# Layer normalisation moved from VectorE to ScalarE, two groups normalised earlier, and another split of the last chunk

### What does this kernel compute?

```python
for layer in (0, 1):
    sa, ca, ga, sb, cb, gb = modulation rows, one per batch
    h = layernorm(x) * (1 + ca) + sa
    x = x + ga * attention(h)          # layer 0: linear attention, with its own layernorm of h first
    h = layernorm(x) * (1 + cb) + sb   # layer 1: softmax attention
    x = x + gb * ffn(h)                # top 2 of 8 experts per token, 128 -> 512 -> 128, gelu
                                       # layer 0: layernorm(ffn + h) * ln_w + ln_b; layer 1: 2 shared experts besides
```

### What does the change do?

The three steps that apply mean and standard deviation (of x, of the inner norm, of x after attention) and that of the expert output leave VectorE for ScalarE: an `Identity` activation per tile with scale rstd and bias -mean*rstd (`normed`). GpSimd makes the bias with two more operations. VectorE multiplies and adds the modulation rows over a whole group in one instruction each. The copy of the high half in `split_h` becomes ScalarE's `high_h`. In layer 0 groups 2 and 3 get buffers of their own (in `yg` and in a free part of `w1`), and their normalisation stands before unit 0. The last chunk of three blocks becomes one of two and one of one. `PLAN` is written anew, the second matmul stage (`down`), `keep_y` and the chunk transposes are placed by it too. Cut to its core:

```diff
-SIZES = (1, 3, 4, 4, 4, 4, 3)
+SIZES = (1, 3, 4, 4, 4, 4, 2, 1)
...
-    (-4, 0, "b2_high, x_stats 0 0, late_rows, x_stats 0 1, x_rstd 0 0, gate_rows, late_sa, x_rstd 0 1, "
-            "late_mods, split_hi 0, split_hi 1, split_hi 2, rows_store0, modulate_tok 0 0, modulate_tok 0 1, "
-            "h_stats 0 0, h_stats 0 1, h_rstd 0 0, late_ca, h_rstd 0 1, normalise 0 0, normalise 0 1, "
...
-    (13, 2, "next_rows 1, next_weights 16, next_weights 17, x_rows 0 2, x_rows 0 3, gather 0 0 21, rank 0 1"),
-    (14, 2, "place 0 1, scatter 0 0 8"),
-    (18, 1, "invert 0 1, load_eid 0 1, scatter 0 0 12, indices 0 1, x_gblb 0 2, scatter 0 0 13, x_gblb 0 3"),
-    (20, 1, "gather 0 1 0"),
-    (20, 2, "gather 0 1 1, gather 0 1 2"),
-    (125, 2, "scatter 1 1 20"),
-    (127, 3, "scatter 1 1 21, scatter 1 1 22, y_load 1 2, y_load 1 3, combine 1 2, add_ffn 1 2, combine 1 3, "
-            "out_store 1 2, add_ffn 1 3, out_store 1 3"),
+    (-4, "b2_high, x_stats 0 0, late_rows, x_stats 0 1, x_rstd 0 0, gate_copy 0, late_sa, x_rstd 0 1, split_hi 0, "
+        "gate_sign 0, x_hat 0 0, split_hi 1, modulate_tok 0 0, x_hat 0 1, split_hi 2, gate_rows 0, h_stats 0 0, "
+        "rows_store0, late_mods, modulate_tok 0 1, h_rstd 0 0, x_stats 0 2, normalise 0 0, h_stats 0 1, "
...
+        "invert 0 0, load_eid 0 0, indices 0 0, x_gblb 0 0, next_weights 5, gather 0 0 0, next_weights 6, "
+        "next_weights 7, next_rows 0, x_gblb 0 1, turn_hn 0 2, gather 0 0 1, turn_hn 0 3, turned_hn 0 2, "
+        "gather 0 0 2, turned_hn 0 3, turn_x 0 0 0, keys 0 2, turned_x 0 0 0, split_hi 8, gather 0 0 3, "
+        "values 0 2, key_max 0 2, base 0 2, keys 0 3, gather 0 0 4, exp_keys 0 2, values 0 3, copy_v 0 2, "
+        "gather 0 0 5, split_hi 9, turn_keys 0 2, key_max 0 3, turn_x 0 0 1, split_hi 10, key_sums 0 2"),
...
+    (11, "keep_y 7, next_rows 1, rank 0 1, next_weights 16, next_weights 17, gather 0 0 21, turn_x 0 0 16, "
+        "route_weights 0 1, place 0 1, down 8, x_rows 0 2, x_rows 0 3, scatter 0 0 4, down 9, scatter 0 0 5"),
+    (15, "keep_y 11, invert 0 1, load_eid 0 1, indices 0 1, scatter 0 0 8, x_gblb 0 2, x_gblb 0 3, scatter 0 0 9, "
+        "turned_x 0 0 16, down 12, split_lo 17, scatter 0 0 10, turn_x 0 0 20"),
+    (18, "gather 0 1 0, down 15"),
+    (22, "gather 0 1 1, down 19, keep_y 19, gather 0 1 2, turned_x 0 1 0, down 20, scatter 0 0 16"),
+    (122, "down 120, scatter 1 1 18, down 121, keep_y 120, scatter 1 1 19, down 122, scatter 1 1 20"),
+    (123, "scatter 1 1 21, keep_y 122, down 123, scatter 1 1 22, shared_cols 123 3, shared_turn 3, shared_add 3, "
+        "y_load 1 2, y_load 1 3, combine 1 2, add_ffn 1 2, combine 1 3, out_store 1 2, add_ffn 1 3, out_store 1 3"),
...
+        own = 11 * TT
+        st6 += [flat(w1_free, D + n * own, [TT, 6]) for n in range(2)]
+        mv += [flat(w1_free, D + n * own + 6 * TT, [TT, 2]) for n in range(2)]
+        veps += [flat(w1_free, D + n * own + 8 * TT, [TT]) for n in range(2)]
+        rstd += [flat(w1_free, D + n * own + 9 * TT, [TT]) for n in range(2)]
+        shift += [flat(w1_free, D + n * own + 10 * TT, [TT]) for n in range(2)]
+        h_tok += [yg[:, p, 0, :, :] for p in range(2)]
+        hn += [yg[:, p, 1, :, :] for p in range(2)]
...
+        def home(l, g):
+            return g if l == 0 else g % 2
...
+                if n >= 2:
+                    pe.wait_ge(sem("hT"), nth(l, g) - 2)
...
+                if home(l, g) >= 2:
+                    pe.wait_ge(sem("x_at"), 1)
...
+            def normed(o, src, p):
+                for t in range(TT):
+                    last = S.activation(o[:, t, :], src[:, t, :], ACT.Identity, bias=shift[p][:, t:t + 1], scale=rstd[p][:, t:t + 1])
+                return last
+
+            def x_hat(l, g):
+                act.wait_ge(sem("x_rstd"), nth(l, g))
+                if g >= 2:
+                    act.wait_ge(sem("mod_cols"), 1)
+                normed(h_tok[g], X[:, tiles(g), :], g).then_inc(sem("x_hat"), 1)
+
+            def normalise(l, g):
+                n = home(l, g)
+                act.wait_ge(sem("x_rstd" if l else "h_rstd"), nth(l, g))
+                normed(hn[n], X[:, tiles(g), :] if l else h_tok[n], n).then_inc(sem("hn"), 1)
+
+            def x2_hat(l, g):
+                act.wait_ge(sem("x2_rstd"), nth(l, g))
+                normed(hn[g % 2], X[:, tiles(g), :], g % 2).then_inc(sem("x2_hat"), 1)
+
+            def z_hat(l, g):
+                z = yg[:, g % 2, 0, :, :]
+                act.wait_ge(sem("z_rstd"), nth(l, g))
+                normed(z, z, g % 2).then_inc(sem("z_hat"), 1)
+
+            def high_h(l, g):
+                act.wait_ge(sem("h2_tok"), nth(l, g))
+                if l:
+                    act.wait_ge(sem(f"x_rows0{g // 2}"), 32)
+                else:
+                    act.wait_ge(sem(f"rows_out{g // 2}"), 16)
+                S.activation(hsplit[:, g // 2, in_half(g), 0:D], hn[g % 2][:, :, :], ACT.Copy).then_inc(sem("h2_high"), 1)
 
...
-            def modulate(l, g, o, scale, shift, done):
-                p = g % 2
-                for t in range(TT):
-                    last = V.scalar_tensor_tensor(out=o[:, t:t + 1, :], in0=X[:, g * TT + t:g * TT + t + 1, :],
-                                                  scalar=mv[p][:, t, 0:1], in1=row(l, g, scale, t),
-                                                  op0=ALU.subtract, op1=ALU.mult)
-                link(last)
-                for t in range(TT):
-                    last = V.scalar_tensor_tensor(out=o[:, t:t + 1, :], in0=o[:, t:t + 1, :], scalar=rstd[p][:, t:t + 1],
-                                                  in1=row(l, g, shift, t), op0=ALU.mult, op1=ALU.add)
-                last.then_inc(sem(done), 1)
+                stats(lambda t: X[:, g * TT + t, :], home(l, g), "x_mv")
+
+            def modulate(l, g, h, scale, shift, done):
+                h = by_batch(h)
+                link(V.tensor_tensor(h, h, rowg(l, g, scale), ALU.mult))
+                V.tensor_tensor(h, h, rowg(l, g, shift), ALU.add).then_inc(sem(done), 1)
...
-            def normalise(l, g):
-                p = g % 2
-                if l:
-                    dve.wait_ge(sem("x_rstd"), nth(l, g))
-                else:
-                    dve.wait_ge(sem("h_rstd"), nth(l, g))
-                for t in range(TT):
-                    src = X[:, g * TT + t, :] if l else h_tok[p][:, t, :]
-                    last = V.tensor_scalar(hn[p][:, t, :], src, mv[p][:, t, 0:1], rstd[p][:, t:t + 1], ALU.subtract, ALU.mult)
-                last.then_inc(sem("hn"), 1)
...
-                link(V.tensor_copy(hi, hn[p][:, :, :]))
-                V.tensor_tensor(lo, hn[p][:, :, :], hi, ALU.subtract).then_inc(sem("h2_split"), 1)
+                V.tensor_tensor(lo, hn[g % 2][:, :, :], hi, ALU.subtract).then_inc(sem("h2_split"), 1)
...
+                    link(V.tensor_tensor(by_batch(z), by_batch(z), rowg(l, g, "gblw"), ALU.mult))
+                    V.tensor_tensor(X[:, tiles(g), :], z, X[:, tiles(g), :], ALU.add).then_inc(sem("x_ffn"), 1)
...
-                        p = g % 2
+                        p = home(l, g) if name in "xh" else g % 2
                         pool.wait_ge(sem(name + "_mv"), nth(l, g))
+                        O.tensor_tensor(shift[p][:, :], mv[p][:, :, 0], minus1[:, :], ALU.mult).then_inc(sem("pool_chain"), 1)
+                        chain[0] += 1
                         link(O.tensor_tensor(veps[p][:, :], mv[p][:, :, 1], eps[:, which, :], ALU.add))
-                        O.tensor_tensor(rstd[p][:, :], veps[p][:, :], neghalf[:, :], ALU.pow).then_inc(sem(name + "_rstd"), 1)
+                        link(O.tensor_tensor(rstd[p][:, :], veps[p][:, :], neghalf[:, :], ALU.pow))
+                        O.tensor_tensor(shift[p][:, :], shift[p][:, :], rstd[p][:, :], ALU.mult).then_inc(sem(name + "_rstd"), 1)
                 return step
```

More of the change, by code:

```diff
@@ L361, in build @@
         rstd = [sb(f"rstd{p}", [P, TT]) for p in range(2)]
+        shift = [sb(f"shift{p}", [P, TT]) for p in range(2)]
+        minus1 = sb("minus1", [P, TT])
         hn = [sb(f"hn{p}", [P, TT, D]) for p in range(2)]
@@ L560, in do, with unit_call @@
                     steps[name](*args)
+            def unit_call(name, u):
+                kind = "_" + units[u][0] if name == "down" else ""
+                do(name + kind, u, *units[u][1:])
             plan = {}
-            for u, place, calls in PLAN:
-                plan[(u, place)] = [(name, *map(int, args)) for name, *args in (c.split() for c in calls.split(", "))]
-            def at(u, place):
-                for call in plan.get((u, place), ()):
-                    do(*call)
-            do("setup")
-            last = len(units)
-            for u in range(min(u for u, _ in plan), max(u for u, _ in plan) + 1):
-                if 0 <= u + 2 < last and units[u + 2][0] == "block" and starts_chunk(units[u + 2][3]):
-                    do("turn_x", *units[u + 2][1:])
```

(135 more changed lines are left out.)

### What does the profiler show before the change?

The page is one execution under the profiler, slowest core; times in us unless marked ns, Lnnn a source line. Parts: engine busy times, 40 slices in busy tenths (PEclk is TensorE's granted clock), DMA queues, the critical chain, the costliest instruction groups (busy, mean ns, idle before and its releaser), DMA issues.

```text
span 493.5 us, 9851 instructions
## 1 busy us (share of the span) xinstructions
PE 349.9 (71%) x2994; PEld 281.8 (57%) x2994; DVE 254.0 (51%) x965; ACT 203.4 (41%) x565; POOL 227.7 (46%) x259
## 2 busy tenths in 40 slices
PE   6383405796986359579999877979787548878870
PEld 3262304695975348449984344969676236766640
DVE  4999978667471049342588973439450113021123
ACT  2143214653343205466853464645234124354430
POOL 8202038747265678713352584054564724453350
PEclk9688556999698879999999999999789969999995
DMA  8843373411441141110004211010411412112004
GB/s 241 299 165 124 109 219 86 150 60 39 96 154 38 39 139 31 44 17 23 17 23 121 52 35 39 0 40 16 79 33 34 113 43 71 39 29 33 23 33 133
DMA packets 28112, 37.97 MB, mean 77 GB/s; under 512 B 4520, under 2 KB 17288, under 8 KB 28064
## 3 DMA queue, kind: packets, MB, share of 16 engines
q1 hardware_dynamic: 22176, 25.18, 16.2%
q0 software_dynamic: 5888, 12.16, 10.4%
HBM read 28.08 MB, written 9.25 MB: 76 GB/s over the span
## 4 chain that ended last, share of the span: by engine, by line
PE 47%; DVE 13%; issue 11%; another core or an unknown queue 11%; ACT 8%; DMA 5%; POOL 2%; ACTq 1%; SPq 0%; POOLq 0%; DVEq 0%
PE pY L697 18%; PE pH L697 15%; PE pA L697 11%; ACT g L1109 4%; DMA xtok<-hrow 2%; PE pT L911 2%; DVE st L1146 1%; DVE ysb L1498 1%; PE pA L701 1%; POOL ytok L1620 1%; ACTq L1109 1%; DMA stage<-in_w 1%; POOL xrow L1612 1%; DMA yg<-ytok 1%
## 5 line engine op out<-in xcount | busy, mean ns | idle before, releaser
L1109 ACT ACTIVATE g<-pH,vecs 128x128 f32<-128x128 f32 x368 | 104.4, 374 | 155.5 <-PE pH L697 67.8
L1620 POOL DMA_INDIRECT ytok<-ysb,y_at x92 | 96.1, 1044 | 129.1 <-DVE ysb L1498 107.7
L1612 POOL DMA_INDIRECT xrow<-xtok,x_at x92 | 92.7, 1007 | 78.2 <-issue 25.5
L697 PE MATMUL pY<-w,g 128*128 x736 | 110.4, 295 | 15.9 <-DVE ysb L1498 6.9
L697 PEld LDWEIGHTS pY<-w,g 128*128 128x128 f32 x736 | 97.9, 203 | 23.6 <-issue 20.4
L697 PE MATMUL pH<-xsT,w 128*128 128x128 f16 x1104 | 88.1, 230 | 10.9 <-issue 5.3
L697 PEld LDWEIGHTS pH<-xsT,w 128*128 x1104 | 74.1, 103 | 20.8 <-issue 17.0
L1498 DVE TENSOR_SCALAR ysb<-pY,wt 128x128 f32<-128x128 f32 x92 | 26.3, 344 | 89.9 <-PE pY L697 58.7
L911 PE MATMUL pT<-ident,xrow 128*128 128x128 f16 x184 | 16.4, 233 | 30.0 <-DMA xrow<-xtok,x_at 27.5
L697 PE MATMUL pH<-xT,w 128*128 128x512 f16 x96 | 26.6, 387 | 12.6 <-ACT g L1109 9.9
L1117 ACT ACTIVATE g<-pH,vecs 128x512 f32<-128x512 f32 x32 | 22.1, 690 | 28.8 <-PE pH L697 17.8
(11 more groups left out here) (213 smaller groups left out, 540.6 us busy)
## 6 DMA issues: line engine op xcount, KB each, us to landing
stage<-in_w SPq DMA_DIRECT2D x18, 256.0 KB
w<-in_w SPq DMA_DIRECT2D x18, 256.0 KB, 6.4
yg<-ytok SPq DMA_DIRECT2D x16, 256.0 KB
rows<-rows_dram SPq DMA_DIRECT2D x2, 1536.0 KB, 8.2
rows<-rows_dram SPq DMA_DIRECT2D x2, 1280.0 KB, 6.4
xtok<-hrow SPq DMA_DIRECT2D x8, 260.0 KB, 6.8
xrow<-xtok,x_at POOLq DMA_INDIRECT x92
ytok<-ysb,y_at POOLq DMA_INDIRECT x92
```

What stands on the lines that cost most here:

```text
L697: return nc.tensor.matmul(o, w, x, start=start, stop=stop)
L1109: last = S.activation(tc(g32[:, u % GR, :], c), tc(pH[u % 2], c), ACT.Gelu, bias=vecs[:, bass.ds(e * FC + b1(l * NE, c), 1)], scale=1.0 / ...
L1612: O.indirect_dma_start(out=xrow[:, ck % 2 * CH + PLACE[i], :], out_offset=None, in_=xtok[l][h], in_offset=bass.IndirectOffsetOnAxis(ap=x_a ...
L1620: O.indirect_dma_start(out=ytok[l][h], out_offset=bass.IndirectOffsetOnAxis(ap=y_at[:, h, i:i + 1], axis=0), in_=ysb[:, ck % 2 * CH + PLAC ...
```

### How fast was the old version?

| | before |
|---|---|
| median of 3 runs | 500.31 us (499.73 to 502.03) |
| the profiled execution's own time | 495.25 us |
| its span | 493.5 us |
| PE busy | 349.9 us, 71% |
| VectorE (DVE) busy | 254.0 us, 51% |
| GpSimd (POOL) busy | 227.7 us, 46% |
| ScalarE (ACT) busy | 203.4 us, 41% |

### What happened to the run time?

The edit cost 4.8% of the run time.

| | before | after |
|---|---|---|
| median | 500.54 us (10 runs) | 526.89 us (10 runs, 520.40 to 534.59) |
| ratio | | 1.048, 95% interval 1.043 to 1.053 |
| the profiled execution's own time | 495.25 us | 526.17 us |
| its span | 493.5 us | 524.1 us |
| mean granted clock | 0.889 | 0.857 |

The change made the kernel 26 us slower. A kernel has a faster and a slower state; medians here are over all executions and ratios over the fast ones alone, so the two can differ a little. First the page of the changed kernel, part 1: span and busy time of each engine.

What follows compares the result with a forecast made beforehand. It took the early VectorE, GpSimd and PE chain, then PE except at half handovers, as the bounds. Start -6 and -2, handover -5, end -2, ScalarE norms +3 were summed to -12: 488 us, between 478 and 499.

Steps and rivals of the forecast that it cites:

- ScalarE's norms mostly hidden, 3 us: On ScalarE between the gelus PE waits for: about 100 norm tiles, up to 38 us, mostly hidden; 3 us charged.
- The forecast's other side: Norms on ScalarE delay a gelu in each dense stretch, a third of 38 us exposed, start not shortened: about 506 us; slower 0.12.
- Start: 6 us back, and 2 for fewer weight splits: First blocks, 75 to 100 us: 6 of PE's 8 idle us regained, plus 2 us for fewer weight splits ahead of block 0.
- Handover: 5 of 16 us back: Near 160 and 170 us: routing of layer 0's second half some three units earlier regains 5 us of 8.18 and 7.66 us stretches.
- End: 2 us: After the last block: a one-block last chunk takes two scatters of 0.96 us and their gaps off the chain, saving 2 us.

### Why was the prediction wrong?

The forecast was 488 us, 12 us faster; the kernel took 526.9 us, 26 us slower. Below, a run is a row of indirect DMAs that GpSimd issues one behind another, 0.3 us between them, and a break is three small idle operations on GpSimd, 3.2 us together. Units are the 124 numbered pieces of the expert layers.

- **Main cause: the new order of GpSimd's indirect DMAs.** The forecast treated the rewritten table of steps as a way to bring work forward, and priced only what it moves (norms, routing, scatters). It never asked what stands next to what on GpSimd: in its sum that effect is nothing, without a reason. This is the step that missed the direction. What it costs is seen in the changed kernel at unit 99: the matmuls for a gelu end at 444.81 us, a run of eight indirect DMAs ends at 448.78, and only at 450.50 does ScalarE start the gelu. With eight breaks put inside the long runs of gathers and scatters, and nothing else changed, the kernel fell from 525.2 to 501.8 us, the level of before; with four it was 510.1. With four breaks behind the runs instead of inside, it took 527.7 us. The two worst places are units 24 to 35 (+14.0 us) and 98 to 107 (+11.7 us), and four breaks took 10.1 and 13.2 us out of them, while breaks behind the runs left them as they were (58.8 and 31.7 us). With the normalisation put back on VectorE and the new order kept, the kernel still took 524.3 us.
- How much of this is the new order's own is less sure. The kernel before has long runs as well, and took 495.6 us with four breaks against 503.0 without. The changed kernel gained 15.1 us from four, so some 8 would be the new order's own, an estimate across chips; eight breaks in the old order were not measured. The changed kernel has more DMAs in runs of eight or longer (72 of 184, against 47 to 57 before, by how strictly the gap of 0.3 us is taken), but where they stand must count too, as some runs go with no silence. The early normalisation of groups 2 and 3 and the split of the last chunk were never tried alone.
- "ScalarE's norms mostly hidden, 3 us": wrong in size, the second cause. With the old order and the norms alone on ScalarE the kernel took 508.4 us against 495.1, so 13 us, uncertain by some 7 as the kernel before itself moved between sets of runs. The two causes do not add up to 26: eight breaks alone took back 23. The work itself was sized well: a tile takes 487 ns and not the gelu's 378 "or less", but tiles overlap, and the 96 of them keep ScalarE busy for 39.4 us, where the forecast had up to 38. What failed is the share taken as exposed. TensorE's transposes waited 28 us for normalised tiles instead of 15.5, while the second matmul stage's waits for gelus did not grow (6.4 us, 6.7 before). The forecast's other side, a third of 38 us exposed and 506 us in all, has nearly the size of this part, but by luck: it put the delay at the gelus. The Trainium skill, "ScalarE: Activation LUTs", "What ACT_TABLE_LOAD costs", gives 186 ns plus 0.833 ns per column and about 93 ns for each per-partition pointer operand: 479 ns with a pointer for scale and one for bias, 386 with a bias alone. By that rule, the trace agrees: 487 and 374 ns.
- "Start: 6 us back, and 2 for fewer weight splits": wrong. The first gather began at 69.4 us before and 69.5 us after. TensorE got the early groups' matmuls, but ahead of the first block, 6.4 us of them at the half level of 1.2 GHz, and the first gelu came 3.2 us later; unit 24 was reached 9 us later (178.0 us instead of 168.8). Bringing work forward fills an idle engine only if it stands in that engine's idle time, and not in front of what the others wait for.
- "Handover: 5 of 16 us back": wrong. The chain of the changed kernel has in the same place (start us, us, what)

```profile
179.17 8.10 another core or an unknown queue
...
225.83 9.31 another core or an unknown queue
```

  The forecast read the pieces of 8.18 us at 160.6 and 7.66 us at 169.8 in the kernel before as a wait for routing. The first ended 1.5 us behind a run of six, like the two above behind runs of 14 and 10. In the second TensorE waited for a gather (11.6 us, its longest wait of this kind). Such waits for gathers did fall, from 27.5 to 2.6 us over the kernel, but the time did not come back.
- "End: 2 us": right in its direction; its size was not tested alone. The last chunk of one block leaves two scatters behind the last `keep_y` (chain, 500 us to the end),

```profile
507.59 0.35 DVE ysb L1453
508.21 0.96 POOL ytok L1574
509.47 0.95 POOL ytok L1574
```

  and the stretch behind the last gelu took 13.6 us instead of 17.6, twice the saving of the forecast.
- That the second matmul stage stood only 0 or 1 unit behind the first in 52 of 124 cases looked like the cause in the table of waits (34.3 us for the gelu, 6.7 before). Put back to two behind everywhere, the kernel took 535.9 us, so this placing by itself is not it; the edit moved the scatters as well, and why it was slower still is open.

What is not settled: how a run and TensorE's silence (no semaphore update of it arrives) hang together. Shown is that the gelu of unit 99 is late with an unbroken run and with a break behind it (5.99 and 6.10 us), and not with a break of 3.2 us inside (0.47 us). Not every run does it, and runs of four can. Nor do the late gelus add up to the loss: the time by which the 124 gelus start later than both their matmuls and ScalarE's instruction before them is 103 us in the trace before, 110 in the changed kernel, 100 with four breaks and 98 with eight. The new order was not tried with fewer DMAs per run by moving steps, without idle work.

### What carries over to other kernels?

When a change rewrites an order, look at each engine's sequence for new neighbours, GpSimd's too, even if that engine is half idle and all its waits are met. A piece of the chain that is put down to an unknown queue deserves the timeline of every engine at that moment before it gets a cause, since what ends together with it may be the cause; a pause put inside a suspect row of DMAs and one put behind it can tell the two apart. Moving work to a less busy engine pays only if its place in that engine's line is no later than where it was, and how much of it is hidden has to be asked of each engine that waits for the results.

### What did the runs show of the hardware?

Runs of indirect DMAs on GpSimd, 1.25 us apart, often go along with silences of TensorE's semaphore updates of 4 to 10 us, in both kernels; many end 0.8 to 3.0 us behind the last DMA of the run, some inside it. It is no strict rule: four scatters can be enough, and eight gathers passed without one. Three updates that belong to about 2 us of matmuls came within 0.22 us (187.28, 187.38 and 187.50 us) behind a run of fourteen that had ended at 185.88. VectorE's updates came through meanwhile (182.38, 183.11 and 183.83 us). With about 13 us of idle work on GpSimd the old kernel was 1.6% faster than without in the same set of runs, and with 26 us of it the changed one was 4.5% faster.

In the stretch of units 98 to 107 the granted clock was 0.86 with the silences, and 1.00 with breaks inside the runs and before the change. Over the whole kernel this does not show: the changed kernel's trace has 150 us at the 1.2 GHz level against 110 before, but that with four breaks has 151 as well.

The profile's slice of an indirect DMA ends before the data have moved: the Trainium skill, "Perfetto Trace Analysis", "DMA Instruction — SWDGE (GPSIMD)", says that this end is that of descriptor generation. The trace agrees: the last scatter's slice ends at 510.42 us and its transfer at 512.97 us.
